# Double-buffered late shared batches, sixteen result buffers, early pads, a table by partitions, 71 tiles and a new drain order in a decoder layer with routed experts

**Trace summary.** The page is one execution under the profiler, slowest core; times in us unless marked ns, Lnnn a source line. Parts: engine busy times, 40 slices in busy tenths (PEclk is TensorE's granted clock), DMA queues, the critical chain, the costliest instruction groups (busy, mean ns, idle before and its releaser), DMA issues.

```text
span 796.7 us, 19065 instructions
## 1 busy us (share of the span) xinstructions
PE 703.1 (88%) x5538; PEld 589.7 (74%) x5539; DVE 535.0 (67%) x1460; ACT 366.1 (46%) x832; POOL 335.3 (42%) x482
## 2 busy tenths in 40 slices
PE   3268989999999999999999997579999999996765
PEld 2156768888888888888887886558888888875654
DVE  2136468877778778877677687767777777763664
ACT  2156485566565665566654552214434444431110
POOL 4231234554455444554424436504444444444340
PEclk9679899999999999999999999979999999996899
DMA  8700001111111111110111245624433333324663
GB/s 298 255 21 10 11 33 48 42 59 33 59 40 46 46 46 46 39 59 19 40 47 41 57 157 179 192 73 144 132 89 100 105 100 95 102 67 147 185 184 118
DMA packets 49139, 70.95 MB, mean 89 GB/s; under 512 B 5797, under 2 KB 32175, under 8 KB 49104
## 3 DMA queue, kind: packets, MB, share of 16 engines
q1 hardware_dynamic: 34848, 44.23, 18.8%
q0 software_dynamic: 6576, 16.95, 5.8%
q10 hardware_dynamic: 7680, 9.32, 3.2%
HBM read 44.09 MB, written 27.43 MB: 90 GB/s over the span
## 4 chain that ended last, share of the span: by engine, by line
PE 71%; DVE 13%; issue 5%; ACT 3%; DMA 3%; SPq 2%; POOL 2%; DVEq 0%; ACTq 0%; POOLq 0%
PE bank L1614 13%; PE bank L1103 11%; PE score_banks L1614 7%; PE bank L1094 6%; PE score_banks L1200 4%; PE score_banks L1087 4%; DVE z L1707 2%; PE bank L1111 2%; PE bank L1121 2%; PE score_banks L1232 2%; PE bank L1622 2%; DMA x_all<-in_x 2%; PE score_banks L1221 2%; PE score_banks L1637 2%; PE bank L1232 2%
## 5 line engine op out<-in xcount | busy, mean ns | idle before, releaser
L1051 POOL DMA_INDIRECT rows_out<-ek,dest_i x72 | 70.6, 980 | 111.1 <-DVE ek L2161 80.1
L908 POOL TENSOR_SCALAR var<-mv 128x2 f32<-128x2 f32 x48 | 9.2, 192 | 172.7 <-DVE mv L1701 172.5
L961 POOL DMA_INDIRECT rows_in<-xs,pos_cur x64 | 70.0, 1093 | 27.4 <-issue 22.1
L1784 DVE TENSOR_REDUCE mx<-score_banks 128x16 f32<-128x1920 f32 x32 | 69.0, 2156 | 10.8 <-PE score_banks L1200 10.8
L801 ACT ACTIVATE th<-bank 128x256 f32<-128x256 f32 x72 | 27.6, 383 | 105.2 <-PE bank L1614 105.2
L598 ACT ACTIVATE p_full<-score_banks 120x1024 f32<-120x1024 f32 x64 | 62.1, 1022 | 20.6 <-PE score_banks L1221 20.6
L2151 DVE SCALAR_TENSOR_TENSOR gate<-th,bank 128x256 f32<-128x256 f32 x72 | 30.3, 421 | 51.4 <-ACT th L801 51.4
L1094 PE MATMUL bank<-w2s_sb,sth 128*128 128x256 f32 x128 | 38.9, 457 | 27.4 <-DVE x_all L1897 21.8
L1614 PE MATMUL bank<-w_hi,xe_hi 128*128 x144 | 58.5, 406 | 1.0 <-DVE xe_lo L2139 1.0
L1103 PE MATMUL bank<-xn_hi,self_hi 128*128 128x256 f32 x180 | 55.5, 309 | 2.5 <-issue 2.5
L1614 PE MATMUL bank<-w_hi,xe_lo 128*128 x144 | 57.7, 401 | 0.0
(11 more groups left out here) (240 smaller groups left out, 2153.9 us busy)
## 6 DMA issues: line engine op xcount, KB each, us to landing
xe<-rows_in SPq DMA_DIRECT2D x72, 128.5 KB
w_raw<-rows_out SPq DMA_DIRECT2D x16, 512.0 KB, 3.7
x_all<-in_x SPq DMA_DIRECT2D x16, 256.0 KB, 2.7
w_sb<-in_w SPq DMA_DIRECT2D x1, 4096.0 KB, 18.8
x3n_rows<-x3n_t ACTq DMA_DIRECT2D x16, 256.0 KB, 2.0
w_raw<-in_w SPq DMA_DIRECT2D x2, 2048.0 KB, 9.1
out<-x_all ACTq DMA_DIRECT2D x16, 256.0 KB, 2.2
w_sb<-in_w SPq DMA_DIRECT2D x1, 2048.0 KB, 23.3
```

The costliest lines, as they stand in the source:

```text
L961: g.indirect_dma_start(out=rows_in[:], out_offset=bass.IndirectOffsetOnAxis(ap=pos_cur[:, j, k:k + 1], axis=0), in_=xs[:, j, k, :], in_off ...
L1051: g.indirect_dma_start(out=rows_out[:], out_offset=bass.IndirectOffsetOnAxis(ap=dest_i[:, s:s + 1], axis=0), in_=ey[:, s, :], in_offset=No ...
L1784: dve.tensor_reduce(mx[:, :, :, 2 * c:2 * c + 2].rearrange("p j r e -> p r j e"), SC[:, :, 0:2 * TT * S].rearrange("p r (j e s) -> p r j e ...
```

**Timings so far.**

- Time, median of 3 runs (lowest to highest): 799.39 us (797.91 to 799.44)
- Profiled execution: time, its span: 798.7 us, 796.7 us
- PE, DVE, ACT, POOL busy, of the span: 88%, 67%, 46%, 42%
- PE busy from 470 to 500, 500 to 520 us: 24.96 of 30, 10.43 of 20 us
- PE busy from 560 to 680 us (expert tiles): 120 of 120 us
- PE busy from 740 to 760, 760 to 780 us: 12.22, 14.49 of 20 us
- granted PE clock, 560 to 680, 720 to 740, 740 to 780 us: 1.00, 0.66, 0.91
- last result of expert tile scattered: about 725 us

**Computes.**

```python
x = x + attn(layernorm(x)); x = x + xattn(layernorm(x), ctx)
xt = layernorm(x).reshape(4096, 256)
scores = softmax(xt @ gate_w.T)              # 8 experts
top_scores, sel = top_k(scores, 2)
# routed: each token goes, times its score, through its two experts
h = silu(xe @ w1[e]) * (xe @ w3[e]); routed = h @ w2[e]
# shared expert: every token
hs = silu(xt @ w1s) * (xt @ w3s); out = hs @ w2s
out = out.at[token].add(routed)
x = x + out
```

**Patch.**

- The late batches alternate between two hidden buffers (`sth`, `th`) and two banks for each of gate, up and down; their split inputs get a buffer each, in the room of the experts' weights.
- The routed results go to 16 buffers in the room of weights that are done with; all loads are issued as soon as the last tile is scattered. Before, there were four buffers and each load waited for a free one. Each batch's second addition and the stores are reordered.
- The pads are written after batch 14's positions are known, 384 rows for each expert, all by SP, behind the load of w2; the scatter of batch 15 waits for them. Before: 128 rows each, half by SP and half by ACT, after batch 15's positions.
- The table is computed with one tile per partition and turned by two transposes on TensorE.
- 71 tiles, not 72.
- In the drain (batches 11 to 15 with shared batches 0 to 7) the calls of all engines stand in another order, shared batches use the banks C, BB, A for A, C, DD and two pairs of split inputs; the last residual of the shared batches stands ahead of the split of w2 on VectorE.
- Some semaphores are merged.

The core of the diff; the reordered call lists of the drain are cut to the end of that of VectorE:

```diff
...
+    PAD = TT + 1
     RESULTS = B * T * TOP_K
-    EXPERT_TILES = TOP_K * NT + E
+    EXPERT_TILES = (TOP_K * B * T + E * (P - 1)) // P
+    assert EXPERT_TILES % 2 == 1
...
-        split_x = ((xn_hi, xn_lo), tuple(t[:].rearrange("p a c n -> p (a c n)").rearrange("p (c t) -> p c t", c=KC)
-                                         for t in (xe_hi, xe_lo)))
+        back_hi, back_lo = ((a, b[:].rearrange("p a c n -> p (a c n)").rearrange("p (c t) -> p c t", c=KC))
+                            for a, b in ((xn_hi, eh_hi), (xn_lo, eh_lo)))
+        room = w13_hi[:].rearrange("p e c n -> p e (c n)")
+        split_x = [(xn_hi, xn_lo)] + [tuple(room[:, e, a * KC * T:(a + 1) * KC * T].rearrange("p (c t) -> p c t", c=KC)
+                                            for a in range(2)) for e in range(E)]
+        late_sh = (sth, th)
...
+        GOT = TT * TOP_K * D
+        assert E * KC * D == HEADS * T == 4 * GOT and E * KC * 2 * D == 8 * GOT and B == 16
+        got = [t[:].rearrange("p e c n -> p (e c n)")[:, n * GOT:(n + 1) * GOT]
+               .rearrange("p (j k d) -> p j k d", j=TT, k=TOP_K)
+               for t, m in ((w2_raw, 4), (w13_raw, 8), (w2_sb, 4)) for n in range(m)]
...
-        def pad_regions(eng, nc_eng, experts):
-
+        def pad_regions(eng, nc_eng):
             eng.wait_ge(padi_s, 1)
-            for e in experts:
-                row = nc_eng.value_load(pad_i[0:1, e:e + 1], min_val=0, max_val=IDLE_ROW)
-                eng.dma_start(rows_in[bass.ds(row, P), :], pad_rows[:]).then_inc(padded, 16)
+            for e in range(E):
+                row = nc_eng.value_load(pad_i[0:1, e:e + 1], min_val=0, max_val=IDLE_ROW - PAD * P)
+                eng.dma_start(rows_in[bass.ds(row, PAD * P), :].rearrange("(a p) d -> p a d", p=P),
+                              pad_rows[:].rearrange("p (a d) -> p a d", a=1).to_broadcast([P, PAD, ROW])).then_inc(padded, 16)
...
-            pad_regions(sp, nc.sync, range(0, E // 2))
             sp.dma_start(w2_raw[:], w2.rearrange("e (c p) n -> p e c n", p=P)).then_inc(raw_in[3], 16)
+            pad_regions(sp, nc.sync)
...
-            def load_got(n, b):
-                if n >= GOT:
-                    sp.wait_ge(sum1_s, max(n // 2 - 1, 0))
-                    sp.wait_ge(fin_s, n - GOT + 1)
-                sp.dma_start(got[:, n % GOT], got_v[b]).then_inc(got_in[n % GOT], 16)
-
-            for k in range(LATE):
-                load_got(2 * k, k)
-                load_got(2 * k + 1, B - LATE + k)
+            load_tile(EXPERT_TILES - 1, 0)
+
+            sp.wait_ge(ey_out[0], 8 * (EXPERT_TILES + 1))
+            sp.wait_ge(ey_out[1], 8 * (EXPERT_TILES - 1))
+            for k in range(B // 2):
+                sp.dma_start(got[k], got_v[k]).then_inc(got_in[k], 16)
+                sp.dma_start(got[B // 2 + k], got_v[B // 2 + k]).then_inc(got_in[k], 16)
...
-            def shared_tanh(b, bank):
+            def shared_tanh(b, bank, h=sth, ring=1):
                 act.wait_ge(a_p, b + 1)
-                after(act, sy_p, b)
-                act.activation(sth[:], half(bank), ACT.Tanh, scale=0.5).then_inc(sth_s, 1)
+                after(act, sy_p, b + 1 - ring)
+                act.activation(h[:], half(bank), ACT.Tanh, scale=0.5).then_inc(sth_s, 1)
...
+            def late_high(k):
+                shared_high(B - LATE + k, tail_x[k].rearrange("p (c t) -> p c t", c=KC), split_x[k][0])
+
             act.wait_ge(tail_in, 16 * LATE)
+            act.wait_ge(a_p, B - LATE)
             act.wait_ge(b_p, B - LATE)
-            shared_high(B - LATE, tail_x[0].rearrange("p (c t) -> p c t", c=KC), xn_hi)
-            tile_step(EXPERT_TILES - 2, 0, ahead3=False, ahead2=False)
-            tile_step(EXPERT_TILES - 1, 1, ahead3=False, ahead2=False)
+            late_high(0)
+            tile_step(EXPERT_TILES - 2, 1, ahead3=False, ahead2=False)
             act.wait_ge(h_p, EXPERT_TILES)
-
-            def store(b, done):
-                act.wait_ge(fin_s, done)
+            late_high(1)
+            tile_step(EXPERT_TILES - 1, 0, ahead3=False, ahead2=False)
+            act.wait_ge(eu_s, EXPERT_TILES)
...
             for k in range(LATE):
                 b = B - LATE + k
-                if k + 1 < LATE:
-                    if k >= 1:
-                        act.wait_ge(b_p, b)
-                    shared_high(b + 1, tail_x[k + 1].rearrange("p (c t) -> p c t", c=KC), split_x[(k + 1) % 2][0])
-                shared_tanh(b, A)
-                if k >= 1:
-                    store(k - 1, 2 * k - 1)
+                shared_tanh(b, (A, C)[k % 2], late_sh[k % 2], 2)
+                if k + 2 < LATE:
+                    late_high(k + 2)
                 if k >= 2:
+                    act.wait_ge(sum2_s, k - 1)
+                    store(k - 2)
                     act.wait_ge(x4_s, b - 1)
-                    store(b - 2, 2 * k - 2)
-            store(LATE - 1, 2 * LATE - 1)
-            for b in (B - 2, B - 1):
-                act.wait_ge(x4_s, b + 1)
-                store(b, 2 * (b - LATE) + 2)
+                    store(b - 2)
+            for k in range(LATE - 2, LATE):
+                act.wait_ge(sum2_s, k + 1)
+                store(k)
+                act.wait_ge(x4_s, B - LATE + k + 1)
+                store(B - LATE + k)
             act.wait_ge(fin_out, 16 * B)
...
+            pool.wait_ge(padded, 16 * E)
             scatter(15)
...
-            for k in range(LATE):
-                add_first(k)
-                if k + 2 < LATE:
-                    late_low(k + 2)
+            late_low(2)
+            for b in range(B - LATE):
+                if b + 3 < LATE:
+                    late_low(b + 3)
+                add_first(b)
...
+            def turn_tables(bank):
+                pe.wait_ge(tab_step, 11)
+                for k in range(2):
+                    i = pe.transpose(bank[0:1, k * P:(k + 1) * P], tile_er[:, k:k + 1], ident[:])
+                i.then_inc(tab_p, 1)
...
             for k in range(LATE):
                 b = B - LATE + k
-                after(pe, su_s, b)
-                shared_up(b, 0, A, *split_x[k % 2])
+                pe.wait_ge(su_s, b - 1)
+                shared_up(b, 0, (A, C)[k % 2], *split_x[k])
+                pe.wait_ge(sh_s, b - 1)
+                shared_up(b, 1, (BB, DD)[k % 2], *split_x[k])
                 if k >= 1:
-                    after(pe, x4_s, b - 1)
-                    shared_down(b - 1, C)
-                after(pe, sh_s, b)
-                shared_up(b, 1, BB, *split_x[k % 2])
-            pe.wait_ge(x4_s, B - 1)
-            shared_down(B - 1, C)
+                    pe.wait_ge(x4_s, b - 2)
+                    shared_down(b - 1, (EE, FF)[k % 2], late_sh[(k - 1) % 2])
+            pe.wait_ge(x4_s, B - 2)
+            shared_down(B - 1, (EE, FF)[LATE % 2], late_sh[(LATE - 1) % 2])
 
 
         @block.vector
...
             def pad_rows_at():
+                dve.wait_ge(base_s, B - 1)
+                dve.tensor_copy(pad_i[:], base[0:1, :]).then_inc(padi_s, 1)
+
+            def make_tables():
                 dve.wait_ge(base_s, B)
-                dve.tensor_copy(pad_i[:], base[0:1, :]).then_inc(padi_s, 1)
-
-            def make_tables():
                 dve.tensor_tensor(cnt[:], base[:], ebase[:], ALU.subtract).then_inc(tab_step, 1)
                 dve.wait_ge(tab_step, 1)
 
                 dve.tensor_scalar(tiles_i[:], cnt[:], 1.0 / P, 0.5 - 0.5 / P, ALU.mult, ALU.add).then_inc(tab_step, 1)
                 dve.wait_ge(tab_step, 2)
-                dve.tensor_copy(tiles[:], tiles_i[:])
-                dve.tensor_copy(tile_end[:], tiles_i[:]).then_inc(tab_step, 1)
+                dve.tensor_copy(tiles[:], tiles_i[:]).then_inc(tab_step, 1)
                 dve.wait_ge(tab_step, 3)
-                for e in range(1, E):
-                    dve.tensor_tensor(tile_end[:, e:e + 1], tile_end[:, e:e + 1], tile_end[:, e - 1:e],
-                                      ALU.add).then_inc(tab_step, 1)
-                    dve.wait_ge(tab_step, 3 + e)
-                t0 = 2 + E
+                dve.tensor_tensor(ends[:], tiles[:].rearrange("p (a e) -> p a e", a=1).to_broadcast([P, E, E]),
+                                  up_to[:], ALU.mult).then_inc(tab_step, 1)
                 dve.tensor_scalar(coef[:], tiles[:], -float(P), float(REGION), ALU.mult, ALU.add).then_inc(tab_step, 1)
-                dve.tensor_tensor(past, iota_t[:].rearrange("p (n a) -> p n a", a=1).to_broadcast([1, EXPERT_TILES, E]),
-                                  tile_end[0:1].rearrange("p (a e) -> p a e", a=1).to_broadcast([1, EXPERT_TILES, E]),
-                                  ALU.is_ge).then_inc(tab_step, 1)
-                dve.wait_ge(tab_step, t0 + 2)
-                dve.tensor_tensor(past_c, past,
-                                  coef[0:1].rearrange("p (a e) -> p a e", a=1).to_broadcast([1, EXPERT_TILES, E]),
-                                  ALU.mult)
```

(284 more changed lines are left out.)

374 lines of the change are left out of this document (166 added, 208 removed).

**Outcome.** The edit saved 3.5% of the run time.

| | before | after |
|---|---|---|
| Time, median (lowest to highest) | 799.41 us (797.91 to 800.07) | 771.12 us (769.38 to 772.93) |
| Ratio, 95% interval | | 0.9649 (0.9621 to 0.9677) |
| Profiled execution: span | 796.7 us | 768.4 us |
| First matmul of tile 0 starts | 525.71 us | 528.04 us |
| Last copy of an expert result ends | 720.21 us | 719.19 us |

The three stretches add up to the difference of the spans: +2.3 us before the first tile, -3.3 us in the tiles, -27.3 us in the end, together -28.3 us.

What follows compares the result with a forecast made beforehand. The prediction took the end to be bound by a serial loop through one hidden buffer, and after the change by the busier engine. Sum: 799.4 - 21 - 2.5 - 2 = 774 us, range 762 to 786.

Steps and rivals of the forecast that it cites:

- The step that failed: In the end, the tanh waits for the previous down projection to read the one hidden buffer, 44.0 us in seven waits.
- The term of the end: Eight late shared batches after the last expert tile: 5.5 us each, 44 us, plus 3 to fill; 21 us less than 68.
- The term of the tiles: In the expert tiles: one tile fewer takes out the distance of two tiles in the chain, 2.5 us.
- The term ahead of the tiles: Between shared batches and tiles: residual first and shorter tables gain 2 us despite larger pads; nothing for the reordered drain.
- its way to the slower side: Larger pads hold the last scatter some 15 us, drain order stalls TensorE ten more, end transfer-bound: about 803 us; slower: 0.03.
- The transfer floor: In the end: two queues' transfers, 33.4% and 14.3% of 85 us, set a floor of 41 us against 47 allowed.

**Why the prediction was right in the total and wrong in three of its steps.**

**The total.** 774 us was forecast, 771.12 us measured: a gain of 28.3 us for 25.5. The terms were off by 6.3 and 0.8 us one way and by 4.3 us the other, so that the total is closer than its largest term is luck.

**The main cause.** 27.3 of the 28.3 us come from the end, where eight late shared batches follow the last expert tile. Before, a down projection followed the one before it after 8.3 to 8.7 us in the middle of the end, since it stood in one chain with product, two additions and residual, and by turns with an up projection or with tanh and gate: the next tanh needed the hidden buffer that the down projection reads, and the next down projection needed the bank that the residual reads. After, TensorE runs without a gap at 4.57 us a batch (1.73 us down, 2.85 us up) for the first seven. With one hidden buffer and one down bank put back together, everything else left as changed, the kernel took 803.6 us, ratio to the kernel before 1.0056 (1.0033 to 1.0079), so all the gain of the end was gone. A turn of 8.6 us there went from the down projection over tanh, the high part of a later input on ScalarE, its low part and the first addition on GpSimd, and three additions and the residual on VectorE, to the next down projection.

**The step that failed: what closed the loop.** The prediction named the single hidden buffer as the cause, from 44.0 us in seven waits of the tanh, and the banks and loads only as part of the change. That was half of it. With the hidden buffer alone put back the kernel took 778.2 us, with the down bank alone 776.6 us: 7 and 5 us lost, against 32 with both. In the new order the loop needs both resources, and either one doubled opens it. In the old order a second hidden buffer alone gave 7 us (792.4 us), since there the next down projection still waited for its bank behind up projection, product, additions and residual.

**How much is the buffers' own is not shown.** With two hidden buffers and one down bank the old kernel took 71.6 us from the last copy of an expert result to the end, the changed one 52.6 us, against 76.5 us before and 49.2 after. By the median times those two kernels are 16 us apart; the profiled execution of the changed one was 3 us below its median. So much of the gain also hangs on what else was changed in the end: the order of calls (the down projection of the batch before stands behind the gate and up halves of a batch, not between them), the second gate and up banks, and the result buffers. Of these only the last were measured alone: with four result buffers and waiting loads the changed kernel took 777.6 us, 6 us more. The changed kernel with single gate and up banks, and the old order with every buffer doubled, were not run. A smaller part lies in the additions: before, five turns of the end had an addition of VectorE of 1.63 us, and two of these another of 1.46 us, beside GpSimd; alone they took 0.69 us. By my estimate from these rows that was 6 us of the end before, and 3 us of the end after.

**The term of the end: -21 us, measured -27.3.** The forecast allowed 5.5 us a batch, taken from TensorE's busy time before, 42.8 us for eight. Part of that time was run at the lower of the two clocks. Busy times of the kernel before by stretch (window, length, each engine with its instructions, granted clock, DMA share, GB/s):

```profile
732.00:736.00 4.00, 3.16 (x8) 2.57 (x9) 2.45 (x4) 0.00 (x0) 1.22 (x1) 0.50 0.70 183
740.00:745.00 5.00, 2.71 (x17) 2.29 (x16) 2.45 (x3) 0.36 (x1) 3.02 (x2) 1.00 0.53 199
```

From 732 to 736 us, after gaps of TensorE, the granted clock was 0.50 (1.2 GHz) and the down projection there took 3.75 us; from 740 to 745 us it was 1.00 (2.4 GHz) and the next one took 1.99 us. Once the engine had no gaps its granted clock stood at 1.00 from 729 to 744 us, and a down projection took 1.89 us, 1.73 us until the next matmul began. A busy time read in a stretch full of waits was too high for a stretch without them. The Trainium skill ("TensorE: Matmul & The Clock Gate", Part 1) ties the engine's clock to how busy it is kept; the traces agree, 0.91 from 740 to 780 us before, with 12.2 and 14.5 of 20 us busy, and 1.00 after with 15 of 15. From 744 us to the end it is VectorE that is busiest, 19.61 of 24 us.

**The term of the tiles: -2.5 us, measured -3.3.** The forecast took the distance of two tiles in the middle, 2.5 us; a tile took 2.7 us over the whole stretch both before and after. The remaining 0.6 us was not looked into.

**The term ahead of the tiles: -2 us, measured +2.3.** The prediction gave the larger pads a price only in its way to the slower side, some 15 us for the last scatter, and that step of it came true: 8 pads of 385.5 KB, behind two loads of 2 MB of which one is w2, kept the DMA engines full from 490 to 515 us (shares of 1.00 to 1.13 in the profile). The scatter of batch 15 stood still on GpSimd for 16.9 us until they had landed. With 128 rows a pad, written after batch 15's positions and with no wait ahead of the scatter, the first tile started at 518.2 instead of 528.0 us and the kernel took 761.5 us, 10 us less. How much of that is the size, the moment or the wait was not told apart. So the reordered drain and tables together were worth some 7.5 us here (525.7 before, 518.2 with small pads), and the large early pads took them back and 2.3 us more. How the 7.5 us divide between drain order, tables and the residual ahead of the split of w2 was not measured.

**The transfer floor.** It was put at 41 us for the end, from the queues' shares before. That was too high: from 719 us to the end of the kernel after the same two queues moved the same 8.39 and 4.20 MB in 45.4% and 24.7% of 49 us, which is 34 us of all engines. So the same bytes took the engines less time than before. The floor did not bind, since 49.2 us passed, though for 15 us the DMA engines were full (share 1.05, 388 GB/s).

**What to carry to other kernels.**

A long wait names a resource in a loop, not the price of that resource: list every resource that the loop passes through, and ask which single one opens it, and in which order of calls. Here two single buffers cost 7 and 5 us alone and 32 together, so undoing one of them would have called it unimportant. Work moved earlier to hide it still has to cross a shared queue: pads three times as large, written early and waited for, cost 10 us against small ones written late.

**What the runs showed of the hardware.**

The GpSimd split of 128x512 took 1.27 us alone and 5.47 us (499.18 to 504.65 us) in the kernel before, beside a two-input VectorE operation of 4.42 us from 499.11 us:

```profile
499.11 4.42 DVE L1903 TENSOR_TENSOR w_lo<-w_raw,w_hi 128x4096 fp32r<-128x4096 f32 x1
```

The Trainium skill ("SBUF — State Buffer", "Who interferes with whom") says that a VectorE instruction with two SBUF inputs contends with a GpSimd instruction that reads SBUF, over a port pair that only one of them can hold; the trace agrees, since 4.42 and 1.27 us, one behind the other, end within 0.2 us of the measured end. The same holds the other way round in the kernel after. These are its VectorE instructions at the point where GpSimd adds twice, from 747.78 us for 2.54 us:

```profile
744.52 0.69 DVE L2220 TENSOR_TENSOR x_all<-w_raw,x_all 128x512 f32<-128x512 f32 x1 [0.51 <-POOL x_all L1082]
...
749.10 1.76 DVE L2220 TENSOR_TENSOR x_all<-w_raw,x_all 128x512 f32<-128x512 f32 x1 [0.52 <-POOL x_all L1082]
```

The same addition took 0.69 us while GpSimd was idle and 1.76 us while it added.

Issuing an indirect transfer from GpSimd was held up in the same way, 0.96 us otherwise. With small late pads one took 4.68 us from 506.33 us, beside a VectorE split of 4.42 us from 505.76 us. The kernel after has the same at another place:

```profile
473.37 3.35 DVE L1926 TENSOR_TENSOR w_lo<-w_raw,w_hi 128x3072 fp32r<-128x3072 f32 x1
474.42 3.14 POOL L974 DMA_INDIRECT rows_in<-xs,pos_cur  x1 [0.30 <-issue]
```

Eleven more in that kernel, from 126.06 to 381.54 us, began inside a VectorE operation of 0.68 us with two SBUF inputs and took 1.42 to 1.47 us. All of them end 0.8 us after the VectorE operation does. With one down bank put back, one that began at 491.55 us beside a VectorE operation whose second input lies in a PSUM bank took 0.97 us. The same section of the Trainium skill infers that building descriptors needs only the write side of the pair, which a two-input VectorE operation leaves free; these transfers went the other way. They read their row numbers from SBUF, but no run here shows whether that is the cause.
